# A gated-linear-attention and FFN layer in split bf16: weight split all up front, gates earlier, epilogue and layer norm on other engines, FFN second product in slots

## What was changed

1. The split of w1 and w2 joins the others: all 256 pieces are split ahead of the first tile, through the same buffers and queues, and the loads of head 0's weights stand behind them.
2. The gates of chunk 0 are issued before the V/G projections, those of chunk 1 ahead of the chunk loop, and those of chunk j+2 at the end of chunk j, before the epilogue of chunk j-1.
3. In the epilogue the two products leave VectorE: one goes to GpSimd, the scale by the norm to ScalarE, the last product to GpSimd.
4. In the layer norm the sum, the normalisation and a float32 evacuation of each transpose are on ScalarE, the small operations on GpSimd.
5. The second FFN product becomes one operation per slot, each with the reads of its own slot.
6. The high and low loads of a weight share one DMA semaphore, and a wait on a DMA semaphore is for all that was issued on it so far.

```diff
@@ waits
+            if is_dma:
+                val = self.cnt[sid]
@@ split
-    split_jobs_w12 = []
...
     add_split("w1", w1_l, w1_hi, w1_lo, 16, 2048)
     add_split("w2", w2_l, w2_hi, w2_lo, 16, 2048)
...
-    def emit_split_w12(n):
...
@@ emit_A0
-            OP("vector", lambda v, xb=xb: v.reduce_sum(ln_sx[xb][:], x_c[xb][:],
-               axis=AXX), reads=[f"x{xb}"], writes=[f"lsx{xb}"])
+            OP("scalar", lambda sc, xb=xb: sc.activation(out=bscr[:], in_=x_c[xb][:],
+               func=AF.Copy, bias=0.0, scale=1.0, accum_out=ln_sx[xb][:]),
+               reads=[f"x{xb}", "cbias"], writes=["bscr", f"lsx{xb}"])
...
-            OP("vector", lambda v, xb=xb: v.tensor_scalar(out=xn_tm[:],
-               in0=x_c[xb][:], scalar1=ln_m[xb][:], scalar2=ln_inv[xb][:],
-               op0=ALU.subtract, op1=ALU.mult),
-               reads=[f"x{xb}", f"lm{xb}", f"linv{xb}"], writes=["xntm"])
+            OP("scalar", lambda sc, xb=xb: sc.activation(out=xn_tm[:],
+               in_=x_c[xb][:], func=AF.Identity, bias=negml[:, xb:xb + 1],
+               scale=ln_inv[xb][:]),
+               reads=[f"x{xb}", f"negml{xb}", f"linv{xb}"], writes=["xntm"])
...
-                OP("scalar", lambda sc, k=k, j=j, bank=bank: sc.activation(
-                   out=xnf_h[k][:, j * C:(j + 1) * C], in_=pb[bank][:, 0:128],
+                OP("scalar", lambda sc, k4=k4, bank=bank: sc.activation(
+                   out=xfull[:, k4 * 128:k4 * 128 + 128],
+                   in_=pb[bank][:, 0:128],
                    func=AF.Copy, bias=0.0, scale=1.0),
-                   reads=[PB[bank]], writes=[f"xnfh{k}_{j}"])
+                   reads=[PB[bank]], writes=[f"xfull{k4}"])
+                OP("scalar", lambda sc, k=k, j=j, k4=k4: sc.activation(
+                   out=xnf_h[k][:, j * C:(j + 1) * C],
+                   in_=xfull[:, k4 * 128:k4 * 128 + 128],
+                   func=AF.Copy, bias=0.0, scale=1.0),
+                   reads=[f"xfull{k4}"], writes=[f"xnfh{k}_{j}"])
...
@@ ahead of the tiles
-    emit_split_until("wk")
-    for c2 in range(2):
-        load_qk("wq", 0, c2)
-        load_qk("wk", 0, c2)
-    emit_split_until("wo")
...
+    emit_split(10 ** 6)
@@ head loop
-            if tile == 0 and h >= 1:
-                emit_split_w12(44)
+            if tile == 0 and h == 0:
+                for c2 in range(2):
+                    load_qk("wq", 0, c2)
+                    load_qk("wk", 0, c2)
+                for half in range(2):
+                    load_vg("wv", 0, half, ext=SPLIT_PIECE_KEYS)
+                    load_vg("wg", 0, half, ext=SPLIT_PIECE_KEYS)
+                load_wo(0)
...
+            emit_gates(0)
 
             for half in range(2):
                 for j in range(JC):
@@ emit_epilogue, after the reciprocal
-                OP("vector", lambda v, jp=jp: v.tensor_tensor(out=gg[:],
+                OP("gpsimd", lambda g, jp=jp: g.tensor_tensor(out=gg[:],
                    in0=gth[jp][:], in1=sil_s[:], op=ALU.mult),
                    reads=[f"g{jp}", "sils"], writes=["gg"])
-                OP("vector", lambda v, ot=ot: v.scalar_tensor_tensor(out=ot[:],
-                   in0=ot[:], scalar=srms[:], in1=gg[:],
-                   op0=ALU.mult, op1=ALU.mult),
-                   reads=[otk, "srms", "gg"], writes=[otk])
+                OP("scalar", lambda sc: sc.activation(out=gg[:], in_=gg[:],
+                   func=AF.Copy, bias=0.0, scale=srms[:]),
+                   reads=["gg", "srms"], writes=["gg"])
+                OP("gpsimd", lambda g, ot=ot: g.tensor_tensor(out=ot[:],
+                   in0=ot[:], in1=gg[:], op=ALU.mult),
+                   reads=[otk, "gg"], writes=[otk])
@@ chunk loop
-            emit_gates(0)
+            emit_gates(1)
             for j in range(JC):
                 x = j % 2
-                if j + 1 < JC:
-                    emit_gates(j + 1)
                 if j > 0:
                     emit_otm_evac(j - 1)
...
+                if j + 2 < JC:
+                    emit_gates(j + 2)
                 if j > 0:
                     emit_epilogue(j - 1)
@@ FFN
-            def f2_grp(t):
...
-            OP("tensor", f2_grp,
-               reads=["wghcs0", "wghcs1", "wglcs0", "wglcs1"] +
-                     [f"h1h_{s}" for s in range(4)] + [f"h1_{s}" for s in range(4)],
-               writes=PB[0:8])
+            for slot in range(4):
+                def f2_slot(t, slot=slot):
...
+                    return last
+                OP("tensor", f2_slot,
+                   reads=[f"wghcs{slot // 2}", f"wglcs{slot // 2}",
+                          f"h1h_{slot}", f"h1_{slot}"],
+                   writes=PB[0:8])
```

More of the change, by code:

```diff
@@ L216, in build_program @@
     bscr = S_("k_bscr", [128, D], BF16)
+    xfull = S_("a_xfull", [128, 512])
+    negml = S_("a_negml", [128, 2])
     ln_sx = [S_(f"k_sx{i}", [128, 1]) for i in range(2)]
@@ L311, in build_program @@
     add_split("wo", wo_l, wo_hi, wo_lo, 8, 2048)
-    _mat_order = ["wq", "wk", "wv", "wg", "wo", "w1", "w2"]
-    split_jobs_w12 = []
-    _sj = split_jobs
-    split_jobs = split_jobs_w12
     add_split("w1", w1_l, w1_hi, w1_lo, 16, 2048)
     add_split("w2", w2_l, w2_hi, w2_lo, 16, 2048)
-    split_jobs = _sj
-    split_ctr_w12 = [0]
+    _mat_order = ["wq", "wk", "wv", "wg", "wo", "w1", "w2"]
     SPLIT_PIECE_KEYS = [f"splh{i}" for i in range(12)] + [f"spll{i}" for i in range(12)]
@@ L370, in emit_split @@
         split_ctr[0] = min(i0 + n, len(split_jobs))
-    W12_PIECE_KEYS = ([f"s12h{i}" for i in range(8)] + [f"s12l{i}" for i in range(8)]
-                      + ["x0a", "x0b", "x1a", "x1b"])
-    def emit_split_w12(n):
[L376 to L405, removed]
     def emit_wgk1_split():
@@ L422, in load_qk @@
         OP("sync", lambda ss, s=s: ss.dma_start(out=bh[c2][:], in_=hi[s]),
-           reads=SCRK(key), writes=[f"{key}hcs{c2}"], dma=True, stream=f"{key}h{c2}")
+           reads=SCRK(key), writes=[f"{key}hcs{c2}"], dma=True, stream=f"{key}{c2}")
         OP("sync", lambda ss, s=s: ss.dma_start(out=bl[c2][:], in_=lo[s]),
-           reads=SCRK(key), writes=[f"{key}lcs{c2}"], dma=True, stream=f"{key}l{c2}")
+           reads=SCRK(key), writes=[f"{key}lcs{c2}"], dma=True, stream=f"{key}{c2}")
     def load_vg(mat, h, half, ext=()):
@@ L433, in load_vg @@
            reads=SCRK(key), writes=[f"{key}hcs{half}"] + list(ext), dma=True,
-           stream=f"{key}h{half}")
+           stream=f"{key}{half}")
         OP("gpsimd", lambda g, s=s: g.dma_start(out=bl[half][:], in_=lo[s]),
            reads=SCRK(key), writes=[f"{key}lcs{half}"] + list(ext), dma=True,
-           stream=f"{key}l{half}")
+           stream=f"{key}{half}")
     def load_w12(mat, jp):
@@ L444, in load_w12 @@
         OP("gpsimd", lambda g, jp=jp, b=b: g.dma_start(out=bh[b][:], in_=hi[jp]),
-           reads=SCRK(mat), writes=[f"{key}hcs{b}"], dma=True, stream=f"{strm}h{b}")
+           reads=SCRK(mat), writes=[f"{key}hcs{b}"], dma=True, stream=f"{strm}{b}")
         OP("gpsimd", lambda g, jp=jp, b=b: g.dma_start(out=bl[b][:], in_=lo[jp]),
-           reads=SCRK(mat), writes=[f"{key}lcs{b}"], dma=True, stream=f"{strm}l{b}")
+           reads=SCRK(mat), writes=[f"{key}lcs{b}"], dma=True, stream=f"{strm}{b}")
     def load_wo(h):
@@ L453, in load_wo @@
                reads=SCRK("wo"), writes=[f"wohcs{dpart}"], dma=True,
-               stream=f"woh{dpart}")
+               stream=f"wo{dpart}")
             OP("sync", lambda s, h=h, dpart=dpart: s.dma_start(
@@ L457, in load_wo @@
                reads=SCRK("wo"), writes=[f"wolcs{dpart}"], dma=True,
-               stream=f"wol{dpart}")
+               stream=f"wo{dpart}")
     def emit_A0(a0tile):
@@ L466, in emit_A0 @@
                out=x_c[xb][:], in_=x_hbm[r0:r0 + C, :]),
-               writes=[f"x{xb}", f"x{xb}a", f"x{xb}b"], dma=True,
-               stream=f"x{xb}")
-            OP("vector", lambda v, xb=xb: v.reduce_sum(ln_sx[xb][:], x_c[xb][:],
-               axis=AXX), reads=[f"x{xb}"], writes=[f"lsx{xb}"])
+               writes=[f"x{xb}"], dma=True, stream=f"x{xb}")
+            OP("scalar", lambda sc, xb=xb: sc.activation(out=bscr[:], in_=x_c[xb][:],
+               func=AF.Copy, bias=0.0, scale=1.0, accum_out=ln_sx[xb][:]),
+               reads=[f"x{xb}", "cbias"], writes=["bscr", f"lsx{xb}"])
             OP("scalar", lambda sc, xb=xb: sc.activation(out=bscr[:], in_=x_c[xb][:],
@@ L473, in emit_A0 @@
                reads=[f"x{xb}", "cbias"], writes=["bscr", f"lsxx{xb}"])
-            OP("vector", lambda v, xb=xb: v.tensor_scalar(out=ln_m[xb][:],
+            OP("gpsimd", lambda g, xb=xb: g.tensor_scalar(out=ln_m[xb][:],
                in0=ln_sx[xb][:], scalar1=1.0 / D, scalar2=None, op0=ALU.mult),
                reads=[f"lsx{xb}"], writes=[f"lm{xb}"])
-            OP("vector", lambda v, xb=xb: v.tensor_tensor(out=ln_v[xb][:],
+            OP("gpsimd", lambda g, xb=xb: g.tensor_tensor(out=ln_v[xb][:],
```

(129 more changed lines are left out.)

## The program it belongs to

```python
def _L0_attn_ref(x, Wq, Wk, Wv, Wg, Wgk1, Wgk2, bgk2, Wo, g_norm_weight):
    # HEADS = 4, D = 1024, DK = 1024, DV = 2048
    q = split(x @ Wq, dk) * dk ** (-0.5)
    k = split(x @ Wk, dk)
    v = split(x @ Wv, dv)
    gk = jax.nn.log_sigmoid(x @ Wgk1 @ Wgk2 + bgk2) / 16.0
    # scan: S = S * exp(g_t)[:, None] + k_t[:, None] * v_t[None, :];  o_t = q_t @ S
    o = jax.vmap(jax.vmap(_gla_scan))(q, k, v, split(gk, dk))
    g = (x @ Wg).reshape(b, n, h, dv)
    o = o * jax.lax.rsqrt(jnp.mean(o * o, axis=-1, keepdims=True) + EPS) * g_norm_weight
    o = o * (g * jax.nn.sigmoid(g))
    return o.reshape(b, n, h * dv) @ Wo

xn = _layernorm(x, axis=-1)                     # x is [8, 2048, 1024], one row of 8 per core
h = jax.nn.relu(jnp.einsum('bsd,dw->bsw', xn, w1) + b1)      # w1 [1024, 4096]
ffn = jnp.einsum('bsw,wd->bsd', h, w2) + b2
x = x + _L0_attn_ref(xn, ...) + ffn
```

## Where the time went without the edit

| what | value |
|---|---|
| time, median of 3 | 5214.01 us (5203.89 to 5214.74) |
| the profiled execution | 5211.76 us, span 5210.2 us on the slowest core |
| TensorE (PE) busy | 3488.0 us, 67% |
| VectorE (DVE) busy | 1419.9 us, 27% |
| ScalarE (ACT) busy | 719.5 us, 14% |
| GpSimd (POOL) busy | 279.1 us, 5% |
| DMA | 431.33 MB, 83 GB/s over the span |
| chain that ended last | PE 64%, DVE 14%, ACT 7%, DMA 7%, issue 6% |

### Profiler output for the unedited kernel

How to read it: one execution, slowest core, us unless ns; L and a number is a source line. 1 busy time by engine, 2 the same in 40 slices (tenths; PEclk the granted TensorE clock), 3 DMA queues, 4 the chain that set the end, 5 groups by cost and what they waited for, 6 DMA issues and landing times.

```text
span 5210.2 us, 51202 instructions; the slowest of 8 cores (5183.5 to 5210.2 us)
## 1 busy us (share of the span) xinstructions
PE 3488.0 (67%) x17640; PEld 2014.8 (39%) x17640; DVE 1419.9 (27%) x2280; ACT 719.5 (14%) x1858; POOL 279.1 (5%) x534
## 2 busy tenths in 40 slices
PE   2054453626998666866997666876997666876997
PEld 1042332314443335544443435544443435544443
DVE  3323232323222233133222233123222233223222
ACT  3311112121000111111000111011000111011000
POOL 1210000000000000000000000000000000000000
PEclk7577776868999788888999788988999788988998
DMA  6952526150222211100222111111222111100222
GB/s 184 287 177 83 147 65 174 39 172 33 101 93 97 65 41 41 65 33 33 101 97 97 61 45 37 65 35 39 93 97 98 60 45 37 65 29 25 82 97 77
DMA packets 189022, 431.33 MB, mean 83 GB/s; under 512 B 22737, under 2 KB 72017, under 8 KB 188770
## 3 DMA queue, kind: packets, MB, share of 16 engines
q0 software_dynamic: 61440, 218.14, 12.1%
q1 hardware_dynamic: 72034, 159.57, 10.3%
q10 hardware_dynamic: 55296, 50.36, 3.1%
HBM read 352.48 MB, written 75.50 MB: 82 GB/s over the span
## 4 chain that ended last, share of the span: by engine, by line
PE 64%; DVE 14%; ACT 7%; DMA 7%; issue 6%; ACTq 1%; DVEq 0%; SPq 0%; POOL 0%; POOLq 0%
PE pb L921 13%; PE pb L569 6%; PE pb L963 5%; PE pb L970 5%; PE pb L967 4%; DVE k_sils L695 4%; PE pb L811 4%; PE pb L859 3%; PE pb L826 3%; PE pb L806 3%; PE pb L863 2%; PE pb L866 2%; PE pb L630 2%; PE pb L633 2%; PE pb L636 2%
## 5 line engine op out<-in xcount | busy, mean ns | idle before, releaser
L963 PE MATMUL pb<-w_wgh,f_h1h 128*128 128x512 bf16 x1024 | 403.3, 394 | 88.1 <-DVE f_h1l L940 88.1
L569 PE MATMUL pb<-t_xnfh,w_wqh 128*128 128x512 bf16 x256 | 101.1, 395 | 513.4 <-DVE h_qf L580 464.5
L921 PE MATMUL pb<-t_xnfh,w_wvh 128*128 128x512 bf16 x1024 | 388.0, 379 | 29.6 <-DVE t_attn L987 29.6
L970 PE MATMUL pb<-w_wgh,f_h1l 128*128 128x512 bf16 x1024 | 403.8, 394 | 0.0
L967 PE MATMUL pb<-w_wgl,f_h1h 128*128 128x512 bf16 x1024 | 403.4, 394 | 0.0
L921 PE MATMUL pb<-t_xnfh,w_wvl 128*128 128x512 bf16 x1024 | 388.1, 379 | 0.0
L921 PE MATMUL pb<-t_xnfl,w_wvh 128*128 128x512 bf16 x1024 | 388.0, 379 | 0.0
L987 DVE SCALAR_TENSOR_TENSOR t_attn<-pb,t_attn 128x512 f32<-128x512 f32 x224 | 146.9, 687 | 640.3 <-PE pb L970 628.3
L806 PE MATMUL pb<-h_v,k_p 128*128 128x256 f32 x256 | 130.9, 667 | 279.4 <-ACT k_otm L672 183.2
L630 PE MATMUL pb<-w_wvh,t_xnfh 128*128 128x256 bf16 x1024 | 287.0, 280 | 39.6 <-ACT h_spf L605 26.9
L859 PE MATMUL pb<-w_woh,h_ogh 128*128 128x512 bf16 x512 | 210.3, 411 | 119.2 <-DVE t_attn L887 67.7
(11 more groups left out here) (146 smaller groups left out, 5255.2 us busy)
## 6 DMA issues: line engine op xcount, KB each, us to landing
t_x<-w_l SPq DMA_DIRECT2D x128, 256.0 KB, 5.1
w_wvh<-w_hi POOLq DMA_DIRECT2D x64, 512.0 KB, 3.9
w_wvl<-w_lo POOLq DMA_DIRECT2D x64, 512.0 KB, 4.6
w_wgh<-w_hi POOLq DMA_DIRECT2D x64, 512.0 KB, 5.5
w_wgl<-w_lo POOLq DMA_DIRECT2D x64, 512.0 KB, 6.2
t_x<-x SPq DMA_DIRECT2D x32, 512.0 KB, 5.2
w_woh<-wo_hi SPq DMA_DIRECT2D x32, 512.0 KB, 5.3
w_wol<-wo_lo SPq DMA_DIRECT2D x32, 512.0 KB, 6.3
```

The source lines that it names most:

```text
L569: last = t.matmul(pb[bk][:, 0:PW], wgt[:, k * 128:(k + 1) * 128], mov[k][:, sl], start=first, stop=(k == 7 and wgt is wl))
L921: last = t.matmul(pb[bank][:, 0:tile_tok], w_ap, mov[k][:, 0:tile_tok], start=first, stop=(k == 7 and lo_pass))
L963: last = t.matmul(pb[bk][:, 0:512], hh, wgh_cs[jpi][:, wsl], start=first[bk], stop=False)
L970: last = t.matmul(pb[bk][:, 0:512], hl, wgh_cs[jpi][:, wsl], start=False, stop=(slot == 3))
```

## Expected

The prediction counted TensorE's waits: -80 (split) - 31 (FFN) + 70 (attention) + 10 (layer norm), about -31 us; with a 13 us weight wait also lost, it said 5172 us, range 5095 to 5245.

## Measured

The edit saved 0.82% of the run time.

The changed kernel takes 5167.7 us (median), the kernel before 5212.8 us: ratio 0.9918, 95% interval 0.990 to 0.9936, so about 43 us faster. Some executions show a lower granted clock on one die or both and take longer; single times and ratios in this document are from executions without it. The profiled execution of the changed kernel took 5188.82 us, span 5187.3 us; its cores span 5145.4 to 5187.3 us, with a median of 5149 us, against 5200 us for the median core of the profiled execution before.

A forecast was written before the change was run, and what follows sets the result against it.

The forecast's parts named there:

- Split of w1 and w2 up front: First tile: 128 pieces moved up front, 290 - 221 + 10, about 80 us saved.
- weight wait: First tile: it also loses a 13 us wait for weights, counted besides the summed terms.
- TensorE's idle time at three heads: First tile, Q projections of the later heads: idle waits of about 97 us each end, 290 us in the sum.
- the gap of some 10 us: First tile: a gap before the early weight loads goes, some 10 us saved.
- FFN slots: Second FFN product: 58 us saved by shorter waits, 27 us given back between slots, net 31 us saved.
- The shorter wait: FFN, wait on f_h1l: only the last bank's evacuation is waited for, 1.8 us saved in each of 32 stops, 58 us.
- the waits between slots: FFN: each slot op waits for TensorE's own end, 0.3 us, 96 times, 27 us given back.
- Attention: Attention chunks: 3 us saved per head, evacuation delayed behind ScalarE's queue; net 4.4 us more per head, 70 us in 16 heads.
- the tail: End of each head's attention chunks: evacuation behind gates, epilogue and scale on ScalarE costs 3.7 us more.
- The way to the other side: Attention epilogue: GpSimd products at 2 us instead of 1.2 add 50 us, 5222 us; chance of slower 0.22.
- Layer norm: Layer norm, now serial on ScalarE and GpSimd: some 10 us more in four tiles.
- Merged DMA semaphores: Weight loads: the merged semaphores change nothing that is waited for, so no time was counted.

## Looking back

### Why the prediction was right in its sum, and where its terms were off

The forecast was 5172 us, faster than 5214 us; the kernel takes 5167.7 us, ratio 0.9918. The cause of the gain is two stages, and a third gives more than half of it back: with the split of w1 and w2 moved up front alone the median core took 60 us less, with the second FFN product in slots alone 74 us less, and the attention stages of the changed kernel take 83 us more. With the epilogue's products back on VectorE and all else as changed, the kernel took 5044.5 us, so the placement of these two products costs it some 119 us (by the median cores of the profiled executions). The terms of the forecast, as they stand there, add up to 5170 us, not 5172, which changes nothing here.

**Split of w1 and w2 up front.** The forecast was 80 us saved, and 13 us of a weight wait besides: 290 us of TensorE's idle time at three heads ends, and 128 more pieces at 1.73 us are added up front. The direction was right, and the size was not: with the weight wait the forecast was 93 us, the first tile up to its projections and gates lost 61 us, and 59 us with this part alone. The idle time at the three heads was rightly sized (their Q/K projections took 292 us less), and so was the gap of some 10 us. Two things were not. The second 128 pieces took 1.85 us each (medians of the cores, from the starts of the loads; the first 128 took the 1.73 us that was forecast), 16 us more in all; why the second half is slower is not known. And the loads and the Q/K projections of head 0 now stand behind the whole split, where part of them had run beside it: from the load of the last piece to the end of these projections it is 40 us instead of 27 us, and the forecast had no term for this 13 us. The rest is small: the weight wait gave 9 us and not 13. The gain itself comes from the pace: TensorE stood idle beside the pieces in both places, but in the three batches a piece took 2.2 to 2.3 us with the DMA engines at 0.83 of their time in a stretch of the first, up front 1.85 us with them busy throughout.

**FFN slots.** The forecast was a net 31 us; the stage lost 66 us in the changed kernel and 70 us with this part alone. The shorter wait (forecast 58 us, measured 50 us) and the waits between slots (27 us, measured 30 us) were about right. The step that failed is the one that was missing: the prediction counted idle time alone. In the kernel before, each of the 32 groups had a stop of 2.75 us ahead of the second product, and behind it on average about six matmuls took 0.63 us instead of 0.38 us; in a stretch of such matmuls (1328 to 1330 us, core 5) the granted clock was 0.50, the lower of the two levels (1.2 instead of 2.4 GHz). The stop of 1.2 us has no such tail: the mean of a matmul of the second product went from 394 to 379 ns, and a group lost the 1.2 us by which the slow matmuls had lengthened it, 38 us over 32 groups. Another 12 us came at the ends of the tiles, from a cause that stays open. When slot 0 was made to wait for the last slot again, the slots otherwise kept, the slow matmuls came back and the FFN took 21 us more than in the kernel before, instead of 70 us less. The Trainium skill, "TensorE: Matmul & The Clock Gate", "What's actually happening", says that the throttled state is the default and that activity releases it; by that rule a stop costs more than its length, and the trace agrees, 2.70 us of stop followed by matmuls of 0.63 us.

**Attention.** The forecast was 3 us saved at chunk 0, 3 us lost at chunk 2, 0.7 us at chunk 3 and 3.7 us in the tail, net 4.4 us per head or 70 us. Measured in the changed kernel: 2.7 us saved at chunk 0, 0.6 us more at chunk 1; 2.6 us lost between chunks 1 and 2, 1.2 us up to chunk 3, and 4.5 us in the tail. Net 5.0 us per head, 83 us in the stage. The mechanism was read rightly from the order of ScalarE's queue: the evacuation of a chunk's result stands behind the gates and behind a scale that waits for the reciprocal (3.35 us) and GpSimd (1.26 us), and TensorE's wait at chunk 2 grew from 8.15 to 11.64 us. The larger part of that is the order of the gates: with the products back on VectorE the wait is still 10.35 us. The tail was the term sized too small. In it the second reciprocal starts 9.6 us behind the first instead of 6.9 us, and the output projection 10.3 us behind the second instead of 8.8 us. The forecast also took all of the loss as idle time, while some of it is slower matmuls: with the move of the products alone TensorE needed 15 us more for the same 512 products of the query with the state. Taken singly, the two parts do not add up exactly: the gates alone saved 42 us of the median core, the products' move alone cost 113 us, 71 us together. The output projections took 9 us less, which the forecast did not have; with the gates alone they took 8 us less.

**GpSimd's product.** The product was estimated at 1.2 us from VectorE's 0.75 us, and takes 1.26 us; the same product (gate times silu) took VectorE 0.69 us. The way to the other side, products of 2 us and 5222 us, did not come about. The Trainium skill, "GPSIMD Engine Reference", "3.1 Elementwise — side-by-side cycle accounting", gives a ratio of 1.96 for a two-input float32 operation of 2048 elements; the traces of this case have 1.26/0.69 = 1.8 at 512 elements.

**Layer norm.** Forecast 10 us more in four tiles; the three later tiles took 8 us more together, 2.7 us each, by the starts of TensorE's matmuls. This part was not run by itself.

**Merged DMA semaphores.** The forecast said that they change nothing that is waited for. That is wrong, though it is not seen in the time: the load of the low half now waits until the high half has landed, as the first of these timeline rows, of the changed kernel, shows. The second row is of the kernel before.

```profile
1806.44 0.54 POOL L399 DMA_DIRECT2D w_wvl<-wv_lo  x1 [3.54 <-DMA w_wvh<-wv_hi]
1811.62 0.54 POOL L435 DMA_DIRECT2D w_wvl<-wv_lo  x1
```

The queue of GpSimd waits 3.54 us there, where the low load of the kernel before was issued right behind the high one. No wait of TensorE in the later tiles ends with one of these loads. What it is worth was not measured by itself.

So that the sum of 5172 us came within 5 us of the time is luck in good part: 32 us too much gain in the first tile and 13 us too little loss in attention stand against 35 us too little gain in the FFN and 9 us in the output projections that were not forecast.

### What to carry to other kernels

Count a stop of TensorE with the matmuls behind it: here 2.75 us of waiting cost another 1.2 us at the lower clock, while 1.2 us of waiting cost nothing more, so the last 1.55 us of a wait were worth 2.7 us. When work is moved from a busy engine to idle ones, follow what stands behind it in their queues: the move freed VectorE of 1.4 us per chunk, but put a scale that waits for the reciprocal ahead of the evacuations that TensorE needs, and cost about 7 us per head. Work that leaves TensorE idle wherever it stands should stand where it runs fastest: here the same pieces took 1.85 us up front and 2.2 to 2.3 us in batches between the heads, where they had fewer buffers and another queue. And what a group of parts is worth is seen only when each is taken back by itself: the changed kernel is 43 us faster, and 119 us more were to be had by leaving one part out.

### What the runs showed of the hardware

The granted clock can fall at the end of a stop or a little behind it. In the kernel before, core 5, the first matmul behind a stop of 2.70 us at 1327.57 us already took 0.59 us. In the run with the slots and the long wait the first five matmuls behind a stop of 2.70 us still took 0.38 us, the next eight 0.59 to 0.63 us (granted 0.50 in a stretch of 2 us among them), one 0.42 us, and then they took 0.38 us again. Not every stop of this length brings it: in the kernel before, 9 to 11 of the 32 groups of a core have no slow matmul and took 21.9 us, the others have eight on average and took 23.6 us for the same 96 matmuls, with the same stop of 2.75 us ahead. A wait of TensorE for its own last matmul, with nothing else due, costs 0.31 us (0.93 us for three of them per group). A two-input product of 128x512 float32 took 1.26 us on GpSimd and 0.69 us on VectorE.
